# The max rows' products moved to the end of a couple, and side work moved ahead in units 0 to 6

**Profiler page.** One profiled execution on the slowest core, in us unless ns is written; L12 is line 12 of the kernel. 1 busy time (PEld: TensorE's weight loads), 2 busy tenths in 40 slices (PEclk: granted clock), 3 DMA queues, 4 the chain that ended last, 5 costly groups with the idle time before them and its releaser, 6 DMA issues.

```text
span 629.5 us, 12299 instructions
## 1 busy us (share of the span) xinstructions
PE 619.7 (98%) x4326; PEld 294.7 (47%) x4326; DVE 417.3 (66%) x1058; ACT 412.8 (66%) x803; POOL 427.4 (68%) x512
## 2 busy tenths in 40 slices
PE   8999999999999999999999999999999999999997
PEld 6443455544545445444444545444454444444443
DVE  7868775757758676676857677586766868565402
ACT  4658667667666666766767677666766666666664
POOL 5840368667786678866788667876776766667653
PEclk9979999999999999999999999999999999999999
DMA  4165753745435354552447454363545633343420
GB/s 145 45 183 162 171 119 84 232 102 150 104 68 201 73 151 106 173 165 47 121 93 234 102 125 109 77 203 84 136 106 143 189 69 94 86 101 68 103 68 17
DMA packets 51997, 75.68 MB, mean 120 GB/s; under 512 B 5984, under 2 KB 19168, under 8 KB 51936
## 3 DMA queue, kind: packets, MB, share of 16 engines
q1 hardware_dynamic: 51916, 74.90, 44.7%
q10 hardware_dynamic: 20, 0.00, 0.0%
HBM read 56.14 MB, written 18.35 MB: 118 GB/s over the span
## 4 chain that ended last, share of the span: by engine, by line
PE 94%; DVE 5%; issue 1%; DMA 0%; ACT 0%; DVEq 0%
PE acc L1201 21%; PE pv L1195 19%; PE st L1225 10%; PE st L1165 8%; PE upb L1225 8%; PE sc L1154 7%; PE upb L1165 4%; PE st L1170 3%; DVE nmax L918 2%; PE st L1070 2%; PE upb L1170 2%; PE st L1113 2%; PE st L1107 1%; PE st L1137 1%; PE upb L1113 1%; PE st L1120 1%
## 5 line engine op out<-in xcount | busy, mean ns | idle before, releaser
L918 DVE TENSOR_REDUCE nmax<-sc 128x1 f32<-128x512 f32 x512 | 328.1, 686 | 170.1 <-PE sc L1154 167.3
L553 POOL TENSOR_TENSOR gated<-gate_at,relu 128x512 f32<-128x512 f32 x111 | 142.0, 1279 | 113.7 <-ACT relu L700 113.1
L695 ACT ACTIVATE probs<-st 128x512 f32<-128x512 f32 x352 | 199.3, 595 | 28.6 <-PE st L1170 18.0
L557 POOL TENSOR_TENSOR g<-gated,relu 128x512 f32<-128x512 f32 x111 | 141.2, 1272 | 16.2 <-POOL gated L553 0.4
L1170 PE MATMUL st<-stacks 32*128 32x512 f32 x352 | 149.0, 581 | 0.0
L1154 PE MATMUL sc<-stacks 32*128 32x512 f32 x512 | 137.1, 495 | 2.1 <-DVE nmax L918 1.8
L1201 PE MATMUL acc<-dn,g 128*128 128x128 f32 x1016 | 137.8, 279 | 0.8 <-issue 0.8
L1195 PE MATMUL pv<-probs,v_aug 128*32 128x512 f32 x1024 | 136.4, 605 | 0.1
L1201 PEld LDWEIGHTS acc<-dn,g 128*128 128x128 f32 x1016 | 125.1, 191 | 20.8 <-issue 18.8
L695 ACT ACTIVATE probs<-upb 128x512 f32<-128x512 f32 x160 | 95.2, 595 | 25.2 <-PE st L1170 20.0
L1165 PE MATMUL st<-m_rows,ones 3*128 3x512 bf16 x352 | 99.0, 386 | 0.2 <-ACT sh L677 0.2
(11 more groups left out here) (188 smaller groups left out, 580.6 us busy)
## 6 DMA issues: line engine op xcount, KB each, us to landing
gate_at<-gate_rows SPq DMA_DIRECT2D x62, 512.0 KB, 6.3
stacks<-q_stack SPq DMA_DIRECT2D x30, 256.0 KB, 6.8
stacks<-k_stack SPq DMA_DIRECT2D x30, 256.0 KB, 6.9
q_stack<-qk_parts SPq DMA_DIRECT2D x28, 256.0 KB, 6.4
k_stack<-qk_parts SPq DMA_DIRECT2D x28, 256.0 KB, 5.5
x_res<-in_x SPq DMA_DIRECT2D x8, 256.0 KB, 7.3
out<-y SPq DMA_DIRECT2D x8, 256.0 KB, 7.1
m_rows<-m_parts SPq DMA_DIRECT2D x95, 4.0 KB
```

The lines of the kernel that those rows point to most:

```text
L553: nc.gpsimd.tensor_tensor(gated[:, u % 2, :], gate_at[:, group % RING, u % GATES, :], relu[:, u % RELUS, :], ALU.mult).then_inc(gated_read ...
L557: nc.gpsimd.tensor_tensor(g[:, u % 2, :], gated[:, u % 2, :], relu[:, u % RELUS, :], ALU.mult).then_inc(g_ready, 1)
L695: nc.scalar.activation(probs[:, u % 2, h, :], ring_b("st", u * QUAD + h)[:], ACT.Exp).then_inc(probs_ready, 1)
L918: nc.vector.tensor_reduce(out=nmax[:, s % 2, at:at + 1], in_=sc_b[tile % SC_BANKS][:], op=ALU.max, axis=AXX, negate=True).then_inc(s_read, 1)
```

**Old kernel.**

| what | value |
|---|---|
| time of three runs | 628.43, 630.48, 630.54 us; median 630.48 us |
| profiled execution: time, span | 631.33 us, 629.5 us |
| TensorE busy | 619.7 us (98%), 4326 instructions |
| TensorE weight loads busy | 294.7 us (47%) |
| VectorE, ScalarE, GpSimd busy | 417.3 us (66%), 412.8 us (66%), 427.4 us (68%) |
| chain that ended last | TensorE 94%, VectorE 5%, issue 1% |
| granted TensorE clock | 0.91 from 20 to 60 us, 1.00 from 60 to 600 us |
| TensorE waits for row maxima, 0 to 620 us | 1.8 us in three |
| landing of stacks from k_stack | 6.9 us from issue (median of 30) |
| first scores of unit 2 | 41.55 us |

**Task.**

```
x: 8 x 512 x 128 float32
xn = layernorm(x)
q, k, v = xn @ Wq.T, xn @ Wk.T, xn @ Wv.T     # 16 heads of 8
q, k = rope(q), rope(k)                       # the angle goes by the batch index
att = softmax(q @ k.T / sqrt(8)) @ v          # 512 x 512 per head and batch
combine = router(xn)                          # sigmoid scores, 4 of 8 groups, 6 of 32 experts, scaled by 2.5
h = relu(xn @ up.T)**2 * combine              # 32 experts of 64
moe = h @ down + relu(xn @ shared_up.T)**2 @ shared_down.T
out = x + att + moe
```

**Patch.** In a couple the weight products come first and start the accumulation, then the scores, and the max rows' products come last, end the accumulation and signal it. In units 0 to 6 (`FIRST_LAG` is 7) the side work and its evacuation stand ahead of the second couple in place of behind it, and the ring's order follows. On VectorE, from batch 1 on, the router's pieces stand behind the row maxima of both couples, in places of their own, and the residual sum stands at the end of unit 1 in place of the start of unit 2.

```diff
-        SUM_UNIT, Y_UNIT = 2, 3
+        SUM_UNIT, Y_UNIT = 1, 3
...
-        ROUTE_MID, ROUTE_END = {0: 0, 3: 3, 4: 4, 7: 6, 8: 7}, {1: 1, 2: 2, 6: 5, 8: 8, 10: 9}
+        ROUTE_AT = {0: (0,), 2: (1,), 3: (2,), 4: (3, 4), 5: (5,), 6: (6,), 7: (7,), 8: (8,), 11: (9,)}
...
                 order += [("st", u * QUAD), ("st", u * QUAD + 1)]
+                second = [("st", u * QUAD + 2), ("st", u * QUAD + 3)]
                 if last:
                     order += [("up", u)]
-                order += [("st", u * QUAD + 2), ("st", u * QUAD + 3)]
+                if u >= FIRST_LAG:
+                    order += second
...
+                if u < FIRST_LAG:
+                    order += second
                 if not last:
                     order += [("up", u)]
...
+            def side_out(u):
...
+                if u < FIRST_LAG:
+                    side_out(u)
                 if u == UNITS - 1:
                     relu_out(u)
                 exponent(u, 2)
                 exponent(u, 3)
...
+                if u >= FIRST_LAG:
+                    side_out(u)
...
                 for tile in SC_AT[u, 1]:
                     row_max(tile)
                 if kt == ATT_KT and q and q % PAIR == 0:
                     att_out(q // PAIR - 1)
                 if n == SUM_UNIT and b:
                     add_residual(b - 1)
...
+                if b and b + 1 < B:
+                    for piece in ROUTE_AT.get(n, ()):
+                        route(b + 1, piece)
...
-                bank_free("st", u * QUAD + h)
                 nc.tensor.matmul(ring_b("st", u * QUAD + h)[:], ones[max_rows_of(h), :], m_rows[max_rows_of(h), u // TT % 2, :],
-                                 start=True, stop=False)
+                                 start=False, stop=True).then_inc(t_done, 1)
 
             def weights_product(u, h):
                 j, kt = u // TT % NQ, u % TT
+                bank_free("st", u * QUAD + h)
                 nc.tensor.matmul(ring_b("st", u * QUAD + h)[:], stacks[rows_of(h), j, 1, kt * P:(kt + 1) * P],
-                                 stacks[rows_of(h), j, 0, :], start=False, stop=True).then_inc(t_done, 1)
+                                 stacks[rows_of(h), j, 0, :], start=True, stop=False)
 
             def couple(u, k):
-                for h in (2 * k, 2 * k + 1):
-                    weights_max(u, h)
                 for h in (2 * k, 2 * k + 1):
                     weights_product(u, h)
                 for tile in SC_AT[u, k]:
                     score(tile)
+                for h in (2 * k, 2 * k + 1):
+                    weights_max(u, h)
...
                     expert_up(u)
+                if u < FIRST_LAG:
+                    side_work(u)
                 couple(u, 1)
...
+                if u >= FIRST_LAG:
+                    side_work(u)
```

More of the change, by code:

```diff
@@ L711, in att_evac @@
                 nc.scalar.activation(att_sb[:], pv_b[:], ACT.Copy).then_inc(att_ready, 1)
+            def side_out(u):
+                b, n, kt, q = u // SLICES, u % SLICES, u % TT, u // TT
+                if kt == MAX_KT and q + 1 < STEPS:
+                    max_rows(q + 1)
+                if v_made(u):
+                    half_out(*v_made(u))
+                if u == 0:
+                    shared_relu(0, 1)
+                if u == GATE0_UNIT:
+                    gate_out(0)
+                if b + 1 < B:
+                    if n in SH_UNIT:
+                        shared_relu(b + 1, SH_UNIT.index(n))
+                    if n == GATE_UNIT:
+                        gate_out(b + 1)
+                if b + 2 < B:
+                    if n == (X_UNIT if b else X2_UNIT):
+                        turned_out(b + 2)
+                    if n == (Q_UNIT if b else Q2_UNIT):
+                        rotate(b + 2, 0)
+                    if n == K_UNIT:
+                        rotate(b + 2, 1)
             act.wait_ge(var_ready, 1)
@@ L998, in _ @@
                 b, n, kt, q = u // SLICES, u % SLICES, u % TT, u // TT
-                mid, end = (ROUTE_MID, ROUTE_END) if b else (ROUTE1_MID, ROUTE1_END)
+                for tile in SC_AT[u, 0]:
+                    row_max(tile)
+                if b == 0:
+                    if n in ROUTE0_MID:
+                        route(0, ROUTE0_MID[n])
+                    if n in ROUTE1_MID:
+                        route(1, ROUTE1_MID[n])
+                    if n == STATS_UNIT:
+                        stats_of(FIRST_X)
+                    if n == AGGR_UNIT:
+                        moments(FIRST_X).then_inc(var_ready, 1)
+                for tile in SC_AT[u, 1]:
+                    row_max(tile)
+                if kt == ATT_KT and q and q % PAIR == 0:
+                    att_out(q // PAIR - 1)
                 if n == SUM_UNIT and b:
                     add_residual(b - 1)
[L1002 to L1008, removed]
+                if b == 0:
+                    if n in ROUTE0_END:
+                        route(0, ROUTE0_END[n])
+                    if n in ROUTE1_END:
+                        route(1, ROUTE1_END[n])
+                if b and b + 1 < B:
+                    for piece in ROUTE_AT.get(n, ()):
+                        route(b + 1, piece)
+                if b and b + FIRST_X < B:
                     if n == STATS_UNIT:
@@ L1012, in _ @@
                         moments(b + FIRST_X).then_inc(var_ready, 1)
[L1013 to L1020, removed]
             add_pair(0)
@@ L1249, in beside, with side_work @@
                     nc.tensor.matmul(st_b[0][:], sup[:, 0:P], xnT[:, 0:T], start=True, stop=True).then_inc(sh_done, 1)
+            def side_work(u):
+                b, n, kt, q = u // SLICES, u % SLICES, u % TT, u // TT
+                if kt == ATT_KT and q and q % PAIR == 0:
+                    att_transpose(q // PAIR - 1)
+                if kt == MAX_KT and q + 1 < STEPS:
+                    max_transpose(q + 1)
+                if v_made(u):
+                    make_half(*v_made(u))
+                if u == 0:
+                    pe.wait_ge(qk32_ready, 4)
+                    nc.tensor.matmul(acc_b[:], sup[:, P:2 * P], xnT[:, 0:T], start=True, stop=True).then_inc(sh_done, 1)
+                if u == GATE0_UNIT:
+                    gate_transpose(0)
+                if b + 1 < B:
+                    if n in SH_UNIT:
+                        shared_up(b + 1, SH_UNIT.index(n))
+                    if n == GATE_UNIT:
+                        gate_transpose(b + 1)
+                if b + 2 < B:
+                    if n == (X_UNIT if b else X2_UNIT):
+                        transpose_x(b + 2)
+                    if n == (Q_UNIT if b else Q2_UNIT):
+                        project(b + 2, 0)
+                    if n == K_UNIT:
+                        project(b + 2, 1)
+                if b and n in SHDOWN_UNIT:
+                    shared_down(b, SHDOWN_UNIT.index(n))
             pe.wait_ge(blank_ready, 1)
```

**Effect.** Run time went up by 2.9%.

The changed kernel takes 648.4 us (648.34 to 648.91) beside 630.5 us for the kernel before on the same chip: the ratio is 1.0292, with a 95% interval of 1.0269 to 1.0315. It is slower by 17.9 us. The profiled execution has a span of 647.1 us, against 629.5 us.

The account below looks back on a forecast made before the run. The prediction took TensorE to bound the kernel, busy for 98% of the span. From 630.5 us it added 23 for the couple's longer first load and took off 1 for the start: 652 us, range 629 to 658 us.

Parts of the forecast that it names:

- The read of the couple: At each couple's head: its first weight load is exposed after 0.76 us of idle loader, the later loads covered.
- The size of that term: Couple's first load 195 ns instead of 91: 0.10 us more per couple, 26 us over 256 couples, entered as +23.
- The reason for the cut: In the couple: the two scores, no longer waiting behind the max rows, take some of the 26 us back.
- The start: Units 0 to 6: earlier side work fills VectorE's 4.68 us wait, but stacks landing after 6.9 us leave at most 1 us.
- The places on VectorE: Later places on VectorE move no wait of TensorE, which waited for VectorE 1.8 us in all.

**Why the prediction was right on the loss and wrong on what came back.**

**The main cause.** With the couple's order put back alone and all else of the change kept, the kernel took 623.3 us in place of 648.4: the order costs 25.1 us, 0.098 us in each of 256 couples. The change puts a float32r product first in the rows of a couple's heads, with a weight load of 181 ns, in place of a bf16 one with a load of 91 ns. The reading is that this first load is not covered by the matmul ahead of the couple. That the first product's type counts, and not the order as such, was shown twice. With the order of the kernel before, and only the max rows' type changed to float32r so that their load is as long, the kernel took 654.0 us, 24 us more. With the change's order and the same wide max rows in second place, it took 648.3 us, the same as with the narrow ones: a load in second place is free at either length. That the cost sits in the load, and not in the first float32r matmul itself, is argued from sizes: the loads differ by 0.09 us, the couples by 0.11 us. No run changed the load alone.

**The read of the couple: right.** The prediction took the first load to be exposed, from the loader's 0.76 us without work ahead of it, while the up product's own load starts ahead of its matmul. The couple's length followed the first product in its heads' rows in every order tried: 0.55 to 0.56 us with bf16 first, 0.66 to 0.67 us with float32r first. The Trainium skill, page "TensorEngine Tiling (Array Packing)", section "Tiling Modes", says that a change of tiling mode drains TensorE. The trace fits this: the couple's products use 32 rows and the matmuls ahead of it 128 rows, and the load starts at 302.24 us, only 0.07 us ahead of the modelled end of the two up products before it (issued from 301.29 us and shown for 1.02 us). The runs did not change a tiling mode, so the drain itself is not shown by them.

**The size of that term: right within a tenth.** The prediction took 0.10 us from the two loads' means (195 and 91 ns), 26 us in all, and cut it to 23 us because scores freed from behind the max rows would take some back. Measured were 0.11 us in a steady couple and 25.1 us over the kernel. The reason for the cut did not hold: with the scores first and the max rows ahead of the products again, the couple stayed at 0.56 us, so the scores, which use the other two heads' rows for one matmul each, have room to spare in any place. What made 25.1 us of the 28 that 256 couples at 0.11 us would cost was in part a wait: in unit 105, 5.63 us long with short couples and 4.65 us in the changed kernel, the longer couples absorb a wait of TensorE for a row maximum.

**The start: the landing was wrong, and the clock was not read.** The prediction saw VectorE wait 4.68 us for the scores of unit 1 and let at most 1 us stay of the side work's move in units 0 to 6, because the stacks of step 2 would land 6.9 us after their issue. That figure is the median of the whole kernel. At the start they landed 3.5 us after it, in the kernel before (34.53 to 38.04 us) as in the changed one, where the scores that waited for them ran at 38.51 us. So the landing did not hold the scores of unit 2 at 41.55 us. VectorE's wait of 4.68 us fell into a stretch of low clock: 6.8 us at 1.2 GHz, against none in the changed kernel. With the order put back and the new places kept, the pv product of unit 7 starts 4.7 us earlier than in the kernel before, and in the changed kernel 3.7 us earlier. But with the scores first, the same new places and 10.2 us at 1.2 GHz, it starts at 71.78 us, just as in the kernel before. The runs of that kernel lie 4.4 us apart between the low clock (629.8 us) and the full one (625.3 to 625.6 us). At this rate the 6.8 us before cost an estimated 3 us, so 1 to 2 us of the 4.7 are left to the new places. Whether the new places also keep the clock up stays open. All 17 runs with the old places whose clock is listed beside the experiments (13 of the kernel before, 4 with wide max rows) have a mean clock of 0.993 to 0.997; the changed kernel and the one with the order put back have 0.999 to 1.000 in all eight, but with the scores first seven of ten runs, and with wide max rows two of four, fell to 0.991 to 0.997.

**The places on VectorE: wrong.** The prediction said that they move no wait of TensorE, from 1.8 us of waits for row maxima in the list of waits. In the kernel before, router pieces and the residual sum stood ahead of the row maxima in unit 2 of each later batch; VectorE came late, and the second score of the next couple started 0.56 us after the first (197.36 and 197.92 us), so that couple lasted 0.99 us. The list of matmul waits did not count this, since products in other rows were marked busy meanwhile. The idle time of the weight loads did: the page before has 9.9 us ahead of the scores' loads that row maxima ended. With the new places and the old order, that unit falls from 5.19 to 4.22 us in batch 1 and by about 0.44 us in each of five later batches, 3.2 us in all behind the start.

**The sum.** The prediction had +23 and -1, so 652 us, and the 648.4 us lie in the range. The runs have +25.1 us for the order, at full clock on both sides. The kernel with the order put back lies 7.2 us below the kernel before (623.3 against 630.5 us; by the ratio of that run's own comparison, 0.9903, it is 6.1 us). An estimated 3 us of that are the granted clock at the start, for which the sum has no term, and some 4 us are the new places, 3.2 of them behind the start. So the term of the order was 2 us too small and that of the places some 3 us, and these two nearly cancel. That the time came out 3.6 us below the forecast is about what the clock gave.

**What to carry to other kernels.**

Where small matmuls in part of the rows follow a full one, look whether the loader stands idle ahead of their first load; if so, try the operand that loads fastest first and let the long load come second, where it was covered here: that was worth 25 us in 256 couples. Before writing off a wait because the list of matmul waits is short, read the idle time before the weight loads too, and compare the start times of the same matmul in its stage from unit to unit. For a transfer on the path, take the landing from that stage and not the median of the kernel. Before crediting a gain at the start to a new order, compare the granted clock of that stretch in both traces: here it made an estimated 3 us of 7.2.

**What was not expected of the hardware.**

A second load in the same rows, of either type, cost nothing: with the wide max rows the product's load began 0.11 us after the first matmul's start and 0.23 us ahead of its own. The float32r and the bf16 matmul of 512 columns last the same once the load is covered (391 and 387 ns in the pages), while a float32r matmul in first place shows 495 to 497 ns, about 0.105 us more, and a bf16 one in first place 386 ns, no more than in second. If the difference is the load, it costs less than the 181 ns of its own record. The bf16 load of the max rows is half as long as the float32r one of the same 3 x 128 weights: 91 against 182 ns. The Trainium skill, page "TensorE: Matmul & The Clock Gate", section "Weight-path perf modes — Fast Weight Load (FWL) and DoubleRow", says that a faster load is used for 128 weights of a type other than FP32. The two loads agree with it, if float32r counts as FP32 there.
